# Half 0 enters the trees ahead of half 1's last output product, and half 1's late share is spread between low parts

**Profile.** One profiled execution on the slowest core, in us unless ns is written; L12 is line 12 of the kernel. 1 busy time (PEld: TensorE's weight loads), 2 busy tenths in 40 slices (PEclk: granted clock), 3 DMA queues, 4 the chain that ended last, 5 costly groups with the idle time before them and its releaser, 6 DMA issues.

```text
span 627.4 us, 9502 instructions
## 1 busy us (share of the span) xinstructions
PE 572.1 (91%) x3262; PEld 409.7 (65%) x3276; DVE 433.1 (69%) x1049; ACT 337.0 (54%) x554; POOL 114.1 (18%) x98
## 2 busy tenths in 40 slices
PE   8776899999979889989898989999899999899997
PEld 4566677888854556557474646556477887477887
DVE  4799545577497667685848677676856567598954
ACT  4074334344426567575656676565744444298742
POOL 0320240242200111104011130111011663100000
PEclk9899999999999999999999999999999999899999
DMA  4122903540005001010101001010000000000001
GB/s 108 53 60 60 264 4 99 126 98 1 1 0 168 1 2 52 1 51 2 51 0 49 2 6 45 0 51 0 2 1 1 1 0 1 0 2 0 2 1 35
DMA packets 43995, 21.90 MB, mean 35 GB/s; under 512 B 14704, under 2 KB 41067, under 8 KB 43958
## 3 DMA queue, kind: packets, MB, share of 16 engines
q1 hardware_dynamic: 43958, 21.42, 13.1%
HBM read 20.82 MB, written 0.52 MB: 34 GB/s over the span
## 4 chain that ended last, share of the span: by engine, by line
PE 70%; DVE 20%; ACT 4%; issue 3%; DMA 1%; SPq 1%; POOL 0%; DVEq 0%
PE ps L1792 9%; PE ps L1705 9%; PE ps L1687 9%; PE ps L1786 9%; PE ps L1916 5%; PE ps L1942 4%; PE ps L1742 3%; PE ps L1764 3%; PE ps L1949 2%; PE ps L1772 2%; ACT cf L641 2%; PE ps L1431 2%; PE ps L1438 2%; DVE zr L1184 2%; PE ps L1601 1%
## 5 line engine op out<-in xcount | busy, mean ns | idle before, releaser
L736 ACT ACTIVATE zr<-ps 128x512 fp32r<-128x512 f32 x96 | 57.5, 599 | 80.8 <-PE ps L1687 77.2
L1184 DVE SCALAR_TENSOR_TENSOR zr<-ps,zr 128x512 fp32r<-128x512 f32 x96 | 64.6, 689 | 48.7 <-ACT zr L736 48.2
L541 POOL TENSOR_TENSOR rstd<-mv,minus_half 128x4 f32<-128x4 f32 x34 | 38.2, 1123 | 270.3 <-DVE mv L937 270.3
L1792 PEld LDWEIGHTS ps<-wl,z 128*128 128x128 f32 x512 | 64.1, 192 | 17.5 <-issue 9.6
L1792 PE MATMUL ps<-wl,z 128*128 128x128 f32 x512 | 68.4, 276 | 0.0
L1786 PE MATMUL ps<-cf,wl 128*128 128x512 f32 x128 | 63.2, 606 | 3.1 <-ACT cf L641 3.1
L808 ACT ACTIVATE z<-ps,vl 128x512 f32<-128x512 f32 x64 | 43.1, 687 | 25.7 <-PE ps L1786 25.6
L1705 PE MATMUL ps<-zr 128*128 128x512 f32 x144 | 46.7, 405 | 8.0 <-DVE zr L1184 7.8
L1438 PE MATMUL ps<-filler 128*128 128x512 bf16 x195 | 49.3, 390 | 1.8 <-POOL filler L530 0.9
L1742 PE MATMUL ps<-cf,wl 128*128 128x512 f32 x96 | 44.6, 600 | 6.1 <-ACT cf L641 6.1
L1687 PE MATMUL ps<-zr 128*128 128x512 f32 x144 | 45.6, 398 | 1.5 <-DVE zr L1112 1.5
(11 more groups left out here) (267 smaller groups left out, 1177.4 us busy)
## 6 DMA issues: line engine op xcount, KB each, us to landing
wl<-in_L_attn_W SPq DMA_DIRECT2D x16, 256.0 KB
big<-in_L_cond_weight SPq DMA_DIRECT2D x32, 64.0 KB, 1.8
arena<-in_L_cond_expert_wi SPq DMA_DIRECT2D x1, 1024.0 KB, 6.9
arena<-in_L_cond_expert_wo SPq DMA_DIRECT2D x4, 256.0 KB, 7.8
big<-in_L_ffn_q_w SPq DMA_DIRECT2D x2, 512.0 KB, 5.5
big<-in_L_ffn_k_w SPq DMA_DIRECT2D x2, 512.0 KB, 6.8
tree_v<-in_L_ffn_v_w SPq DMA_DIRECT2D x2, 512.0 KB, 7.0
arena<-in_L_cond_share_wi SPq DMA_DIRECT2D x1, 768.0 KB, 6.9
```

The lines of the kernel that those rows point to most:

```text
L541: nc.gpsimd.tensor_tensor(rstd[:, half, :], mv[:, half, :, 1], minus_half[:, :], ALU.pow).then_inc(S_["rstd"], 1)
L736: nc.scalar.activation(hidden_part(h, n, 0), ps[h][:, n % 2, :], ACT.Relu).then_inc(S_[k + "_hi"], 1)
L1184: V.scalar_tensor_tensor(hidden_part(h, n, 1), ps[h][:, n % 2, :], 0.0, hidden_part(h, n, 0), ALU.max, ALU.subtract).then_inc(S_[k + "_lo" ...
L1792: ins = T.matmul(ps[h][:, 2, tok(h, i)], z(h, c)[:, tok(h, i)], wl[s][:, 4 * D + FF + c * D:4 * D + FF + (c + 1) * D], start=False, stop=( ...
```

**Timings so far.**

| what | value |
|---|---|
| median of three runs | 627.87 us |
| profiled execution: its own time, its span | 629.14 us, 627.4 us |
| granted clock of TensorE, share of the full one | 0.992 |
| TensorE matmul busy (PE) | 572.1 us, 91% |
| VectorE busy (DVE) | 433.1 us, 69% |
| ScalarE busy (ACT) | 337.0 us, 54% |
| GpSimd busy (POOL) | 114.1 us, 18% |
| Relu of the trees, ScalarE (line 872) | 687 ns each |
| mask of the trees, VectorE (line 1405) | 749 ns each |

**Task.**

```python
# experts: type_label selects one of 5, here 3 occur; plus 2 shared ones
h  = relu(x @ wi[type]);  eo = h @ wo[type]
s0 = relu(x @ swi[0]) @ swo[0];  s1 = relu(x @ swi[1]) @ swo[1]
w  = softmax(relu(concat(eo[:, 0], s0[:, 0], s1[:, 0]) @ g1) @ g2)
y  = eo * w[0] + s0 * w[1] + s1 * w[2]

def tree(y):                       # q, k and v: one tree each
    cur = 0
    for _ in range(4):             # 15 nodes, 16 leaves
        cur = 2 * cur + 1 + (y . node_w[cur] + node_b[cur] >= 0)
    sel = one_hot(cur - 15, 16)
    hidden = relu(y @ w1[leaf] + b1[leaf]) * sel
    return sum over leaves of hidden @ w2[leaf] + sel @ b2

attn = softmax(q k^T / sqrt(128));  x = x + attn v
```

**Patch.** VectorE's share of half 1's last but one expert is cut in three, one operation group behind each of the low parts 17, 18 and 19 of half 1, with half 0's decision behind the third. TensorE scores half 0's nodes ahead of half 1's last output product, and the entry to the trees alternates between the halves. The high parts of `cf` move from GpSimd to ScalarE; the low part of half 0 stays on GpSimd, that of half 1 moves to VectorE. Four warming matmuls are dropped.

```diff
@@ -627,9 +627,8 @@
             split_weights("g", L2S + TYPES, (4,))
             for t in range(TREES - 1):
                 split_tree_out(t)
-            for h in HALVES:
-                pool.wait_ge(S_["g_out"], h + 1)
-                split(cf[:, h], lambda part: (xn_r, xf_r)[part][:, h], "h_xl")
+            pool.wait_ge(S_["g_xf"], 3)
+            nc.gpsimd.tensor_tensor(xf_r[:, 0], cf[:, 0], xn_r[:, 0], ALU.subtract).then_inc(S_["h_xl"], 1)
 
 
         @block.scalar
@@ -849,12 +848,20 @@
                 if step == 2:
                     act.wait_ge(S_["g_tr"], 2)
                     copy(x_part(1, 0), ps[1][:, 2, :], "g_xf")
+                if step == 22:
+                    tree_high(0)
+
+            def tree_high(h):
+
+                act.wait_ge(S_["g_out"], h + 1)
+                copy(xn_r[:, h], cf[:, h], "g_xf")
 
             experts("g", L2S + TYPES, L2S, enter_goal)
-
-
-            def leaf_number(t):
-                for h in HALVES:
+            tree_high(1)
+
+
+            def leaf_number(t, halves=HALVES):
+                for h in halves:
                     act.wait_ge(S_["h_lb"], 2 * t + h + 1)
                     copy(z(h, 12 + t), ps[h][:, 3, :], "h_lbc")
 
@@ -871,8 +878,8 @@
                         act.wait_ge(S_["h_mask"], 2 * (n - 3) + h + 1)
                     nc.scalar.activation(z(h, 4 + n % 3), ps[h][:, n % 2, :], ACT.Relu,
                                          bias=cols[:, R_LEAF + n:R_LEAF + n + 1]).then_inc(S_["h_relu"], 1)
-                    if n == 0 and h == 1:
-                        leaf_number(0)
+                    if n == 0:
+                        leaf_number(0, (h,))
                     if h == 0:
                         high(n - 1, 1)
                     else:
@@ -1117,7 +1124,7 @@
 
             mixture(1)
 
-            def experts(k, n_ffns, shares, coef, second, enter):
+            def experts(k, n_ffns, shares, coef, second, enter, by_parts=False):
                 order = Order(LAG[k], n_ffns)
                 lead, late, last, m = n_ffns - shares, n_ffns - 2, n_ffns - 1, shares + 1
                 both = order.lag + late * FC
@@ -1196,9 +1203,21 @@
                         late_share(0)
                     if step == order.items:
                         last_share(0)
-                    if step == both + 4:
+                    if step == both + 4 and not by_parts:
                         late_share(1)
+                    if step == both + 5 and by_parts:
+                        gated(1)
+                    if step == both + 6 and by_parts:
+                        share(1, late)
+                    if step == both + 7 and by_parts:
+                        own.link(V.tensor_tensor(z(1, shares), z(1, shares), z(1, shares - 1), ALU.add))
+                        decisions(0)
                 last_share(1)
+
+            def decisions(h):
+                dve.wait_ge(S_["h_sc"], h + 1)
+                V.tensor_scalar(dec[:, h], ps[h][0:TREES * LEAVES, 3, :], node_bias[:, 0:1], 0.0, ALU.add, ALU.is_ge
+                                ).then_inc(S_["h_dec"], 1)
 
             def enter_experts(step):
                 if step == 0:
@@ -1359,17 +1378,20 @@
             V.scalar_tensor_tensor(leaf_rows[:, :], leaf_rows[:, :], kc[0:TREES * QUAD, K_LOW:K_LOW + 1], leaf_b2[:, :],
                                    ALU.mult, ALU.add).then_inc(S_["p_hot"], 1)
             dve.wait_ge(S_["ld_g"], 16 * (4 + L2S + TYPES))
-            experts("g", L2S + TYPES, L2S, type_mask, gate2b, enter_goal)
-
-
-            for h in HALVES:
-                dve.wait_ge(S_["h_sc"], h + 1)
-                V.tensor_scalar(dec[:, h], ps[h][0:TREES * LEAVES, 3, :], node_bias[:, 0:1], 0.0, ALU.add, ALU.is_ge
-                                ).then_inc(S_["h_dec"], 1)
-            for h in HALVES:
+            experts("g", L2S + TYPES, L2S, type_mask, gate2b, enter_goal, by_parts=True)
+
+
+            def selection(h):
                 dve.wait_ge(S_["h_cnt"], h + 1)
                 V.tensor_scalar(selt[:, h], ps[h][0:TREES * QUAD, 2, :], kc[0:TREES * QUAD, K_GOAL:K_GOAL + 1], None,
                                 ALU.is_equal).then_inc(S_["h_stc"], 1)
+
+            selection(0)
+            dve.wait_ge(S_["g_xf"], 4)
+            dve.wait_ge(S_["g_out"], 2)
+            V.tensor_tensor(xf_r[:, 1], cf[:, 1], xn_r[:, 1], ALU.subtract).then_inc(S_["g_xl"], 1)
+            decisions(1)
+            selection(1)
             def final_scores(h):
                 dve.wait_ge(S_["h_s"], h + 1)
                 sc = grouped(ps[h][:, 3, 0:TILES * S])
@@ -1875,6 +1897,13 @@
                     turns_back(1)
                 if step == 3:
                     turn_layers_out(1)
+                if step == 24:
+                    node_scores(0)
+
+            def node_scores(h):
+                pe.wait_ge(S_["g_out"], h + 1)
+                T.matmul(ps[h][0:TREES * LEAVES, 3, :], node_t[:, :], cf[:, h], start=True, stop=True
+                         ).then_inc(S_["h_sc"], 1)
 
             def enter_goal(step):
                 if step == 1:
@@ -1884,34 +1913,30 @@
 
 
             pe.wait_ge(S_["ld_h"], 16 * 2 * TREES)
-            keep_warm(4, ps[0][:, 1, :])
-            for h in HALVES:
-                pe.wait_ge(S_["g_out"], h + 1)
-                T.matmul(ps[h][0:TREES * LEAVES, 3, :], node_t[:, :], cf[:, h], start=True, stop=True
-                         ).then_inc(S_["h_sc"], 1)
-            for h in HALVES:
+
+            def node_counts(h):
                 pe.wait_ge(S_["h_dec"], h + 1)
                 T.matmul(ps[h][0:TREES * QUAD, 2, :], path[:, :], dec[:, h], start=True, stop=True
                          ).then_inc(S_["h_cnt"], 1)
 
-            def leaf_number(t):
+            def leaf_number(t, halves=HALVES):
                 r = slice(t * QUAD, t * QUAD + LEAVES)
-                for h in HALVES:
+                for h in halves:
                     if t == 0:
                         pe.wait_ge(S_["h_stc"], h + 1)
                     else:
                         pe.wait_ge(S_["h_lbc"], 2 * (t - 1) + h + 1)
                     T.matmul(ps[h][:, 3, :], leaf_val[r, :], selt[r, h], start=True, stop=True).then_inc(S_["h_lb"], 1)
 
-            def leaf_hidden(n):
+            def leaf_hidden(n, halves=HALVES):
                 t, c = divmod(n, LFC)
                 if c == 0:
                     pe.wait_ge(S_["h_w"], t + 1)
-                for h in HALVES:
+                for h in halves:
                     if n >= 2:
                         pe.wait_ge(S_["h_relu"], 2 * (n - 2) + h + 1)
                     if n == 0:
-                        pe.wait_ge(S_["h_xl"], h + 1)
+                        pe.wait_ge(S_[("h_xl", "g_xl")[h]], (1, 3)[h])
                     for m, (a, b) in enumerate(CROSS):
                         ins = T.matmul(ps[h][:, n % 2, :], tree_part(t, a)[:, c * P:(c + 1) * P], (xn_r, xf_r)[b][:, h],
                                        start=(m == 0), stop=(m == 2))
@@ -1964,7 +1989,16 @@
                                    start=True, stop=True, tile_position=(0, q * QUAD))
                 ins.then_inc(S_["h_s"], 1)
 
-            for n in range(TREES * LFC + 2):
+            node_counts(0)
+            leaf_hidden(0, (0,))
+            node_scores(1)
+            leaf_number(0, (0,))
+            leaf_hidden(0, (1,))
+            node_counts(1)
+            leaf_hidden(1, (0,))
+            leaf_number(0, (1,))
+            leaf_hidden(1, (1,))
+            for n in range(2, TREES * LFC + 2):
                 if n < TREES * LFC:
                     leaf_hidden(n)
                 if n in NUMBERED:
```

**Effect.** Run time went down by 0.8%.

The changed kernel takes 623.43 us (median of six runs, 622.84 to 624.52) against 628.62 us for the kernel before in the same comparison (six runs): a ratio of 0.992, 95% interval 0.9905 to 0.9936, so 4.0 to 6.0 us off. The profiled execution took 624.26 us with a span of 622.5 us, 4.9 us less than before.

The account below looks back on a forecast made before the run. The prediction took TensorE alone to bound the kernel from 550.98 us on, with VectorE in the chain before. Savings of 3.0 + 0.5 + 1.5 = 5.0 us gave 622.9 us, range 621.4 to 624.6.

Parts of the forecast that it names:

- What sets the end: TensorE alone bounds the trees once half 1's first output product there starts; that start near 546.0 instead of 550.98 us.
- The wait for the low part: TensorE's 3.34 us wait before output product 17: with the low part first, that product starts 3.0 us earlier.
- The clock: Output product 17 to the last: without the wait TensorE keeps its upper clock, 3.3 instead of 3.78 us, 0.5 us off.
- The entry: From the last output product to the trees' first of half 1: half 0's early tree work saves 1.5 us.
- the last share: A small term added to the 1.4 us from half 1's result to the first low part: 0.1 us more off.
- decision, count, selection and VectorE's subtraction: Operations in half 1's remaining chain after its scores, counted at 0.75, 0.41, 0.7 and 0.7 us.
- The danger: Without four warming matmuls the clock falls in the ramp: about 0.24 us more per matmul, ending at 628.2 us; slower 0.03.
- the add's 1.61 us: Third operation of half 1's last but one share on VectorE, after 0.69 and 0.70 us, ahead of the low part.

**Why the prediction was right.**

The prediction was 622.9 us (range 621.4 to 624.6), 5.0 us off the 627.87 of the page before; measured were 623.43 us and a ratio of 0.992 (4.0 to 6.0 us off).

Main cause: VectorE had put three operations of half 1's late share (it weighs the last but one expert and adds it to the sum) ahead of a low part (what the rounding of an operand left) that TensorE's next output product, the 17th of half 1, was waiting for. With only these three moved behind later low parts, the ramp (from half 0's late share to the trees' first output product of half 1) became 3.51 us shorter, of 5.02 us for the whole change, and the time fell to 0.9927 of the kernel before (0.9900 to 0.9953). Other runs split these 3.51 us: the third operation, an add, was slowed by GpSimd (0.92 us, from the kernel before with GpSimd held back), and the wait was followed by a lower clock of TensorE (0.84 us, from the kernel before with warming matmuls in the wait); about 1.75 us is left for the three operations at their usual length. Behind the ramp the chain of waits runs on TensorE alone up to the last 4 us, and the stretch takes as long as before (76.42 us before, 76.41 after), so what is saved in the ramp reaches the end.

- **What sets the end.** The prediction said that the trees are TensorE's alone once the first output product of half 1 has started, and put that start at 546.0 instead of 550.98. It came at 546.09.
- **The wait for the low part.** Predicted 3.0 us off the start of output product 17; measured 3.08 (7.92 to 4.84 us from half 0's late share). TensorE's wait fell from 3.34 to 0.26 us.
- **The clock.** Predicted that two matmuls would go back from 1.05 to 0.62 us and that products 17 to 19, with half 0's scores among them, would take 3.3 instead of 3.78 us; measured 0.62 and 3.26. With warming matmuls put into the wait of the kernel before, the granted clock from product 17 to 19 was 1.00 instead of 0.59, these products (there without the scores) took 3.08 us, and the ramp was 0.84 us shorter; the clock is the smaller part, the wait the larger.
- **The entry.** Predicted 1.5 us from the last output product on; measured 1.42. The terms behind it were 1.4 from half 1's result to the first low part of the trees (measured 7.51 to 6.16 us, so 1.35) and 0.1 on the last share (2.56 to 2.52, so 0.04). The path was partly another. Between half 1's scores and its leaf number the prediction counted decision, count, selection and VectorE's subtraction, 0.75 + 0.41 + 0.7 + 0.7 = 2.56 us. It took 2.60 us (539.62 to 542.22), but there the chain of waits of the changed kernel runs through TensorE's own products in their new order, two hidden products of 0.93 and 0.90 us among them; half 1's selection ended at 542.11, about 0.1 us before TensorE was free. That the sizes agree there is in part luck.
- **The danger.** The prediction named a fall of the clock, with the four warming matmuls gone, as what could eat the gain. It did not come: the granted clock was 1.00 from 531.99 to 538.57 us and from 539 to 546 us.

One thing was read too simply. The prediction took the add's 1.61 us as a cost of the share. Only 0.69 of it is: GpSimd's subtraction for half 0 ran from 533.09 to 534.35, and the add, begun at 533.30, ended 0.55 us after it. The two lines in the timeline of the kernel before (the add's 1.61 us in the chain of waits are 1.60 here):

```profile
533.09 1.26 POOL L568 TENSOR_TENSOR xf_r<-cf,xn_r 128x512 fp32r<-128x512 f32 x1
533.30 1.60 DVE L1175 TENSOR_TENSOR z<-z 128x512 f32<-128x512 f32 x1
```

In the kernel before with only GpSimd's parts of half 0 held back until the low part is made, the add took 0.69 us. The sum came out all the same because the change takes the whole add out of the way, slowed or not; that the misread cause did not matter was luck. For a kernel with the early entry of half 0 but the late share in one piece it did not: I expected 0.5 us from it, as if the add stayed at 1.61; its ramp was 1.36 us shorter than before, its time 1.0 to 4.0 us.

The Trainium skill says in SBUF — State Buffer, section "SBUF: two separate sides", that VectorE and GpSimd share a port pair under an exclusive lock, which an operation of VectorE with two inputs in SBUF contends for against one of GpSimd that reads SBUF; whichever starts first holds it for its whole length and the other blocks. The traces of the kernel before and of that with the parts held back agree: 1.61 us with GpSimd's subtraction already under way, 0.69 us without.

**What to carry to other kernels.**

When one engine serves two consumers, look at which of its results ends a wait, and give that one the first place; the rest goes in pieces into the gaps in which the consumer has work. Price a long operation by its usual length and ask of the rest what ran beside it: in the kernel before, holding GpSimd back by one wait took the add from 1.61 to 0.69 us, without any other reordering, and the ramp was 1.77 us shorter, of which 0.85 came from the clock, which held in that one execution. Before adding two gains, see whether one of them keeps the clock up for the other: with the late share left in one piece, the early entry shortened the ramp by 1.36 us with the clock fallen (granted 0.65 on average from output product 17 to 19) and by 2.96 us with warming matmuls that held it at 1.00.

**What the runs showed of the hardware.**

- VectorE's add of two tiles in SBUF took 0.69 us alone and 1.61 us when GpSimd's subtraction had begun 0.21 us before it. When the add began first (533.18 against 533.45, in the kernel with the early entry and the late share in one piece) it took 0.69 us and the subtraction took 1.56 us instead of 1.26.
- In the kernel before, the granted clock of TensorE was still 1.00 in the first 0.6 us behind a wait of 3.34 us and 0.50 (1.2 of 2.4 GHz) from 537 to 539 us; from 540 to 541 us it was 1.00 again.
- After a wait of 2.44 us the clock fell to 0.50 in the trace of the kernel with the early entry and the late share in one piece (two matmuls 1.05 us) and stayed at 1.00 in that of the kernel before with only GpSimd's parts of half 0 delayed (0.62 us). Behind shorter waits it was 1.00: 0.26 us in the changed kernel, 0.79 us in the kernel before with only the share spread.
